# Graph convolutions of a four-layer graph network: row products folded into the left projection, both contexts in split passes, statistics by accumulation

## The chip, the cores and the metric

The kernel runs on one core of one Trainium2 chip. The metric is the device time of one execution in microseconds. The engines are named as the profile names them: PE is TensorE (matmuls), PEld its weight loads, DVE is VectorE, ACT is ScalarE, POOL is GpSimd, SP issues the DMAs. DVE and ACT can read PSUM, the memory that PE writes; everything else here lies in SBUF.

## The reference, cut to what matters

Sixty-four graphs of 128 nodes with 384 features pass through four layers, each followed by a residual and a layer norm. Layers 0 and 2 are attention. Layer 1 is a graph convolution done twice (two weight sets) and layer 3 the same convolution once. The convolution is, for each graph:

```python
u = jnp.einsum('bid,bjd->bij', h, h) / temper          # row products
a = jax.nn.softmax(u, axis=-1)
delta = a * adjacency_matrix
attn = delta / (jnp.sum(delta, axis=-1, keepdims=True) + 1e-10)
hl = h @ wl.T + b_l                                    # left, self, right projections
hs = h @ ws.T + b_s
hr = h @ wr.T + b_r
ctx = upper(attn) @ hl + diag(attn) * hs + lower(attn) @ hr
o = (ctx - mean) / sqrt(var + LN_EPS) * g + beta
h = relu(o)
```

After the second convolution of layer 1 and after layer 3 comes `x = layernorm(x + h)`. The first convolution has neither residual nor layer norm.

## The kernel before, in words

The program has five phases over DRAM tensors: attention, convolution, convolution, attention, convolution. The convolutions are phases 2, 3 and 5 (`ph["k"]` is 0, 1, 2 for them). Phase 2 has no residual (`ph["r"]` is None); phases 3 and 5 have one. Every phase is a loop of 32 pairs of graphs; g is 0 or 1 in a pair. Each engine has its own instruction list, written out by hand in a function `step(i, s)`, and the lists meet in semaphores (`wait_ge`, `then_inc`), so the order in which a function calls its helpers is the order on that engine.

Precision comes from splitting a float32 number x into a rounded part "hi" (type fp32r) and a rest "lo" = x - hi. A product then takes three fp32r passes: hi*hi, hi*lo, lo*hi. A plain float32 matmul is done by PE in two passes, which the trace shows as two records.

A convolution pair goes like this. PE multiplies the transposed rows hT with themselves in plain float32 (`products_of_rows`, L562), DVE takes the negated row maximum (L1105, L1112), ACT the exponential (L774), DVE multiplies by the adjacency matrix and sums (L1125), takes the diagonal (L1133) and the denominator (L1136). PE does three projections of nine passes for each graph (`project`, L580); DVE copies left and right out of PSUM with their bias (L1158), ACT the self part scaled by the diagonal (L790), to which POOL adds the scaled bias (L1387). PE transposes delta (L587), DVE masks it into an upper and a lower triangle (L1165). The context, triangle times projection, is done in split passes for graph 0 alone (L608): ACT makes the hi parts (L795, L799), POOL the lo part of the sides (L1392) and DVE that of delta (L1170). Graph 1 uses plain float32 (L598, L599) straight from the copies. DVE adds the self part (L1046) and the closing of the pair runs one step late: batch-norm statistics (L1051, L1057), the factor on POOL (L1358 to L1363), centre and gain (L1062), scale and shift (L1071), relu and residual (L1081), the second statistics (L853, L860), their factor on POOL (L1251, L1254) and the final scaling on DVE (L867). PE also transposes the next pair's rows (L366), ACT copies them twice (L765, L767), POOL makes their lo part (L1380).

Of the kernel before, what the change touches and what calls it, by code (L numbers as in the profile page):

```python
# [21 lines left out]
FP32 = mybir.dt.float32  # L22
# [13 lines left out]
def build(nc: bass.Bass, t, out: bass.AP):  # L36
# [43 lines left out]
    with ctx:  # L80
# [8 lines left out]
        most = [max(len(ph["weights"]) for ph in PHASES[s::2]) for s in range(2)]  # L89
        w_hi = [sb(f"w_hi{s}", [128, most[s], C, D], FP32R) for s in range(2)]  # L90
        w_lo = [sb(f"w_lo{s}", [128, most[s], C, D], FP32R) for s in range(2)]
        vec = [sb(f"vec{s}", [128, 5, D]) for s in range(2)]
# [6 lines left out]
        ln_eps = sb("ln_eps", [128, 1])  # L99
        x_in = [sb(f"x_in{s}", [128, 2, D]) for s in range(2)]  # L100
# [13 lines left out]
        xT_hi = sb("xT_hi", [128, C, G2], FP32R)  # L114
        xT_lo = sb("xT_lo", [128, C, G2], FP32R)
# [21 lines left out]
        hT = sb("hT", [128, C, G2])  # L137
        u_nmax = [sb(f"u_nmax{g}", [128, 1]) for g in range(2)]
# [12 lines left out]
        dT = [sb(f"dT{g}", [128, 2, N]) for g in range(2)]  # L151

        dT_hi = sb("dT_hi", [128, 2, N], FP32R)
        dT_lo = sb("dT_lo", [128, 2, N], FP32R)
        side_hi = sb("side_hi", [128, 2, D], FP32R)
        side_lo = sb("side_lo", [128, 2, D], FP32R)
# [9 lines left out]
        diag_bias = [room[g][6] for g in range(2)]  # L166
        c_stats = [sb(f"c_stats{g}", [128, 6]) for g in range(2)]
        c_mv = [sb(f"c_mv{g}", [128, 2]) for g in range(2)]
        c_rs = [sb(f"c_rs{g}", [128, 3]) for g in range(2)]
# [8 lines left out]
        U_BANKS = bank[4:6]  # L178
# [32 lines left out]
        hT_ready, hT_hi_ready, hT_lo_ready = sem("hT_ready"), sem("hT_hi_ready"), sem("hT_lo_ready")  # L211
        u_in_psum, u_nmax_ready, u_bias_ready, u_exp_ready = sem("u_in_psum"), sem("u_nmax_ready"), sem("u_bias_ready"), sem("u_exp_ready")
        delta_ready, diag_ready, den_ready, d_eps_ready = sem("delta_ready"), sem("diag_ready"), sem("den_ready"), sem("d_eps_ready")
        proj_in_psum = sem("proj_in_psum")
        self_ready, sides_ready = sem("self_ready"), sem("sides_ready")
        diag_bias_ready, biased_ready = sem("diag_bias_ready"), sem("biased_ready")

        sides_hi_ready, sides_lo_ready = sem("sides_hi_ready"), sem("sides_lo_ready")
# [4 lines left out]
        c_rs_step = sem("c_rs_step")  # L223
        c_gain_ready, c_out_ready = sem("c_gain_ready"), sem("c_out_ready")

        CONSTS = 7

        B_LEFT, B_RIGHT, GAIN, SHIFT, B_SELF = range(5)

# [1233 lines left out]
```

## Time and profile before

| | us |
|---|---|
| median of 3 runs | 2722.49 (2721.98 to 2723.7) |
| profiled execution, its own time | 2727.75 |
| span of its trace | 2726.0 |
| PE busy | 2615.0 (96%) |
| PEld busy | 2412.2 (88%) |
| DVE busy | 2392.4 (88%) |
| POOL busy | 1575.0 (58%) |
| ACT busy | 1503.7 (55%) |

Busy time overlaps between engines. A busy PE is not a PE at its peak: matmuls are pipelined and their ends are modelled, so the distance from one start to the next is the cost. The same holds for DVE and ACT: an instruction's shown length overlaps the next one's by about 0.08 to 0.1 us when they stand back to back. In the trace the first convolution runs from 602 to 1070 us, the second to 1547 us and the third from 2229 us to the end.

### The profile page before, as it was taken

The page shows a single profiled execution, that of the slowest core. Times are in us where ns is not written, and L with a number is a line of the kernel's source. Part 1 is how long each engine was busy: PE and PEld are TensorE (multiplying, and loading weights), DVE is VectorE, ACT ScalarE, POOL GpSimd, SP SyncE. Part 2 cuts the span into 40 slices and gives each one's busy share as a digit, 9 for nine tenths or more (in the row PEclk, how much of TensorE's full clock was granted, in tenths as well). Part 3 has the DMA queues.
Part 4 walks back from the last instruction along what each step waited for, and adds up shares of the span by engine and source line. Part 5 has one row for each costly group of instructions (what it writes and reads, how often), then busy time and mean ns, then how long its engine had stood idle before and what let it go on. Part 6 is the DMA issues. An engine that isn't in the chain of part 4 may idle for free.

```text
span 2726.0 us, 72772 instructions
## 1 busy us (share of the span) xinstructions
PE 2615.0 (96%) x21504; PEld 2412.2 (88%) x21504; DVE 2392.4 (88%) x5552; ACT 1503.7 (55%) x5201; POOL 1575.0 (58%) x2123
## 2 busy tenths in 40 slices
PE   7999999989999999999999899999999999999997
PEld 6999999979999999988888888989988988888887
DVE  5888888877777778999999999999999989999999
ACT  5777777765444444433334367666676653333433
POOL 2444444446555656666666556656656666666665
PEclk9999999999999999999999999999999999999999
DMA  4222222213212123222232221121122122222222
GB/s 130 66 77 77 77 69 69 74 61 113 67 62 67 62 67 116 88 79 94 77 96 77 91 92 58 58 77 58 58 67 67 58 73 77 93 80 89 84 85 65
DMA packets 177939, 210.98 MB, mean 77 GB/s; under 512 B 13776, under 2 KB 177872, under 8 KB 177872
## 3 DMA queue, kind: packets, MB, share of 16 engines
q1 hardware_dynamic: 177872, 210.16, 24.5%
q8 instruction: 33, 0.54, 0.1%
q14 instruction: 34, 0.28, 0.0%
HBM read 147.20 MB, written 62.91 MB: 77 GB/s over the span
## 4 chain that ended last, share of the span: by engine, by line
PE 49%; DVE 24%; issue 18%; POOL 6%; DVEq 1%; ACT 1%; DMA 0%; POOLq 0%; ACTq 0%; SPq 0%
PE score_psum L580 14%; PE bank L423 7%; PE bank L401 5%; PE score_psum L460 4%; PE bank L608 4%; POOL prob L1327 3%; PE score_psum L442 3%; DVE prob L1071 3%; DVE score L907 2%; PE bank L494 2%; PE bank L562 2%; PE bank L478 2%; DVE abs_max L926 2%; POOL y L1282 2%; PE bank L366 2%
## 5 line engine op out<-in xcount | busy, mean ns | idle before, releaser
L697 ACT ACTIVATE prob<-score,neg_max 128x128 f32<-128x128 f32 x1536 | 596.8, 394 | 300.2 <-DVE neg_max L916 300.2
L580 PE MATMUL score_psum<-w_hi,xT_hi 128*128 128x384 f32 x1728 | 598.9, 347 | 3.1 <-issue 3.1
L580 PE MATMUL score_psum<-w_hi,xT_lo 128*128 128x384 f32 x1728 | 581.8, 337 | 0.0
L580 PE MATMUL score_psum<-w_lo,xT_hi 128*128 128x384 f32 x1728 | 581.8, 337 | 0.0
L1392 POOL TENSOR_TENSOR side_lo<-score,side_hi 128x384 fp32r<-128x384 f32 x192 | 201.7, 1051 | 302.9 <-ACT side_hi L795 302.9
L401 PE MATMUL bank<-xT_hi,w_hi 128*128 128x256 f32 x1152 | 337.2, 293 | 12.6 <-DVE xT_lo L877 12.6
L580 PEld LDWEIGHTS score_psum<-w_hi,xT_hi 128*128 128x128 f32 x1728 | 324.9, 188 | 3.3 <-issue 3.3
L580 PEld LDWEIGHTS score_psum<-w_lo,xT_hi 128*128 128x128 f32 x1728 | 325.2, 188 | 0.0
L580 PEld LDWEIGHTS score_psum<-w_hi,xT_lo 128*128 128x128 f32 x1728 | 324.6, 188 | 0.0
L401 PE MATMUL bank<-xT_hi,w_lo 128*128 128x256 f32 x1152 | 322.8, 280 | 0.0
L401 PE MATMUL bank<-xT_lo,w_hi 128*128 128x256 f32 x1152 | 322.6, 280 | 0.0
L697 ACT ACTIVATION_READ_ACCUMULATOR prob<-score,neg_max 128x1 f32 x1536 | 295.0, 192 | 0.0
L907 DVE SCALAR_TENSOR_TENSOR score<-score_psum,s_add 128x768 f32<-128x768 f32 x256 | 243.7, 952 | 52.6 <-PE score_psum L442 48.4
L795 ACT ACTIVATE side_hi<-score 128x384 fp32r<-128x384 f32 x192 | 101.0, 526 | 291.9 <-DVE score L1158 291.9
L1387 POOL TENSOR_TENSOR score<-score,prob 128x384 f32<-128x384 f32 x192 | 219.8, 1145 | 59.9 <-ACT score L790 59.9
L916 DVE TENSOR_REDUCE neg_max<-score 128x6 f32<-128x768 f32 x256 | 242.5, 947 | 3.4
L401 PEld LDWEIGHTS bank<-xT_hi,w_hi 128*128 128x128 f32 x1152 | 217.5, 189 | 21.1 <-issue 13.9
L401 PEld LDWEIGHTS bank<-xT_lo,w_hi 128*128 128x128 f32 x1152 | 218.2, 189 | 0.0
L401 PEld LDWEIGHTS bank<-xT_hi,w_lo 128*128 128x128 f32 x1152 | 217.3, 189 | 0.0
L1380 POOL TENSOR_TENSOR xT_lo<-hT,xT_hi 128x384 fp32r<-128x384 f32 x192 | 202.6, 1075 | 25.3 <-ACT xT_hi L767 25.3
L460 PE MATMUL score_psum<-ident,prob 128*128 128x128 f32 x1536 | 198.8, 275 | 17.6 <-DVE score L907 10.1
L774 ACT ACTIVATE u_exp<-bank,u_bias 128x128 f32<-128x128 f32 x192 | 69.0, 363 | 258.6 <-DVE u_bias L1112 258.5
(114 smaller groups left out, 6778.0 us busy)
## 6 DMA issues: line engine op xcount, KB each, us to landing
between<-y_out SPq DMA_DIRECT2D x256, 192.0 KB, 1.9
x_in<-between SPq DMA_DIRECT2D x128, 384.0 KB, 3.9
x_res<-between SPq DMA_DIRECT2D x96, 384.0 KB, 3.4
adj_in<-in_adj SPq DMA_DIRECT2D x160, 128.0 KB, 3.1
x_in<-in_x SPq DMA_DIRECT2D x32, 384.0 KB, 3.3
x_res<-in_x SPq DMA_DIRECT2D x32, 384.0 KB, 3.3
out_dram<-y_out SPq DMA_DIRECT2D x64, 192.0 KB, 1.9
w_raw<-in_L_gnn_Wq SPq DMA_DIRECT2D x2, 576.0 KB, 5.8
```

The source lines that it names most:

```text
L401: last = nc.tensor.matmul(dst, w[a][:, weight, c, m * 128:(m + 1) * 128], xT[b][:, c, :], start=n == 0, stop=n == len(steps) - 1)
L423: last = nc.tensor.matmul(PROJ_BANKS[g][:, 0:D], xT[a][:, c, g * N:(g + 1) * N], w[b][:, 2, c, :], start=n == 0, stop=n == len(steps) - 1)
L460: last = nc.tensor.transpose(SCORE_BANKS[r][:, m * 128:(m + 1) * 128], prob[g][:, r, m, :], ident[:, :])
L580: last = nc.tensor.matmul(dst, xT[a][:, c, g * N:(g + 1) * N], w[b][:, weight, c, :], start=x == 0, stop=x == len(steps) - 1)
L608: last = nc.tensor.matmul(dst, d[a][:, x, :], h_of[b][:, x, :], start=z == 0, stop=z == len(steps) - 1)
L697: last = nc.scalar.activation(prob[g][:, r, m, :], score[g][:, r, m, :], ACT.Exp, bias=neg_max[g][:, hd:hd + 1], accum_out=p_sum[g][:, hd: ...
L795: nc.scalar.activation(side_hi[:, x, :], (h_left[0], h_right[0])[x], ACT.Copy).then_inc(sides_hi_ready, 1)
L907: nc.vector.scalar_tensor_tensor(score[g][:, rs, :, :].rearrange("p r m q -> p (r m) q"), score_psum[:, rs, 0:D], SCALE_L0 if ph["masked"] ...
L916: nc.vector.tensor_reduce(neg_max[g][:, half * H:(half + 1) * H], score[g][:, 2 * half:2 * half + 2, :, :].rearrange("p r m q -> p (r m) q ...
L1380: nc.gpsimd.tensor_tensor(xT_lo[:, :, cols], hT[:, :, cols], xT_hi[:, :, cols].bitcast(FP32), ALU.subtract).then_inc(hT_lo_ready, 1)
L1387: nc.gpsimd.tensor_tensor(h_self[g], h_self[g], diag_bias[g], ALU.add).then_inc(biased_ready, 1)
L1392: nc.gpsimd.tensor_tensor(side_lo[:, x, :], (h_left[0], h_right[0])[x], side_hi[:, x, :].bitcast(FP32), ALU.subtract).then_inc(sides_lo_re ...
```

## The change

- **Row products.** hT, its plain copy, is gone. For each graph the transposed rows lie beside the left weight in one tile (`hx`), so that one matmul of 512 columns gives the row products (128) and the left projection (384), in nine split passes (`rows_and_left`).
- **Softmax input.** DVE copies the row products out of PSUM negated and scaled, with the row minimum accumulated, in one instruction; ACT reads that copy.
- **Projections.** DVE does all three copies with bias, self included; the scaled self bias and its addition on POOL are gone. The diagonal scales the self part inside the context sum.
- **Contexts.** Both graphs take split passes. So there are four `side_lo` on POOL for each pair, four `side_hi` on ACT, two `dT_hi` on ACT and two `dT_lo` on DVE.
- **Rows of the next pair.** One copy on ACT instead of two; their lo part moves from POOL to DVE.
- **Statistics.** The sums come with the instructions that write the rows (`accum_out`), the squares from an ACT pass with the negated mean as bias, the negated mean and the factors from POOL for both graphs at once. The final scaling moves from DVE to ACT.

The diff, cut to its core:

```diff
-                def products_of_rows(I, g):
-                    pe.wait_ge(hT_ready, n + 1)
-                    for c in range(C):
-                        cols = hT[:, c, g * N:(g + 1) * N]
-                        last = nc.tensor.matmul(U_BANKS[g][:, 0:N], cols, cols, start=c == 0, stop=c == C - 1)
+                def rows_and_left(I, g, first):
+                    pe.wait_ge(hT_hi_ready, n + 1)
+                    pe.wait_ge(hT_lo_ready, n + 1)
+                    for x, (a, b, c) in enumerate(steps):
+                        last = nc.tensor.matmul(LU_BANKS[g][:, :], x_of(a, ws, c, g), hx[b][ws][:, c, g * N:g * N + D + N],
+                                                start=x == 0, stop=x == len(steps) - 1)
...
                 def context(I, g, first):
-                    if g == 1:
-                        nc.tensor.matmul(dst, dT[g][:, 0, :], h_left[g], start=True, stop=False)
-                        nc.tensor.matmul(dst, dT[g][:, 1, :], h_right[g], start=False, stop=True).then_inc(ctx_in_psum, 1)
-                        return
+                    pe.wait_ge(dT_hi_ready, n + 1)
+                    pe.wait_ge(dT_lo_ready, n + 1)
+                    for x, (hi_ready, lo_ready) in enumerate(((left_hi_ready, left_lo_ready), (right_hi_ready, right_lo_ready))):
+                        pe.wait_ge(hi_ready, n + 1)
+                        pe.wait_ge(lo_ready, n + 1)
+                        for z, (a, b) in enumerate(passes):
+                            last = nc.tensor.matmul(CTX_BANKS[g][:, 0:D], d[a][:, g, x, :], h_of[b][:, g, x, :], ...)
...
 (ScalarE)
+                    if cph:
+                        square_context(cph, ci, 0)
+                        square_context(cph, ci, 1)
+                    exp_u(I, 0)
+                    left_high(I, 0)
+                    exp_u(I, 1)
+                    left_high(I, 1)
+                    if resid:
+                        square_result(cph, ci, 0)
+                        square_result(cph, ci, 1)
+                    right_high(I, 0)
+                    split_weights(p + 1, split_here(i))
+                    delta_high(I, 0)
+                    delta_high(I, 1)
+                    if cph:
+                        for g in range(2):
+                            (normalise if resid else relu)(cph, ci, g)
+                    right_high(I, 1)
+                    if not is_last(i):
+                        opening_xT(J, 0)
+                        opening_xT(J, 1)
...
+            def normalise(ph, i, g):
+                act.wait_ge(y_factor_step, 4 * A + 4)
+                nc.scalar.activation(y_out[g], y[g], ACT.Identity, bias=y_shift[:, g:g + 1], scale=y_scale[:, g:g + 1])
...
 (VectorE)
+                nc.vector.scalar_tensor_tensor(c_sum[g], h_self[g], d_diag[g][:, 0:1], CTX_BANKS[g][:, 0:D],
+                                               ALU.mult, ALU.add, accum_out=c_total[:, g:g + 1]).then_inc(c_sum_ready, 1)
+                nc.vector.tensor_scalar(u_neg[g][:, :], U_BANKS[g], -SCALE_GCN, None, ALU.mult, ALU.min,
+                                        accum_out=u_bias[g][:, 0:1]).then_inc(u_ready, 1)
...
 (GpSimd)
+                def step(i, s):
+                    if cph:
+                        context_mean(cph, ci)
+                        context_factor(cph, ci, 1 - s)
+                    side_low(I, 0, 0)
+                    side_low(I, 1, 0)
+                    if cph and cph["r"] is not None:
+                        result_mean(cph, ci)
+                    side_low(I, 0, 1)
+                    if cph and cph["r"] is not None:
+                        result_factor(cph, ci)
+                    side_low(I, 1, 1)
```

The order on ACT, pair 1 of the second convolution (phase 3), before. `score` and `prob` are the spaces in which the projections and closing rows lie, 0 and 1 the graph:

```order
L774 ACTIVATE u_exp0,u_sum0<-bank4,u_bias0 128x128
L774 ACTIVATE u_exp1,u_sum1<-bank5,u_bias1 128x128
L795 ACTIVATE side_hi<-score0 128x384
L782 ACTIVATE prob0<-vec0,d_diag0 128x384
L782 ACTIVATE prob1<-vec0,d_diag1 128x384
L795 ACTIVATE side_hi<-score0 128x384
L790 ACTIVATE score0<-score_psum,d_diag0 128x384
L799 ACTIVATE dT_hi<-dT0 128x256
```

The same pair now, from the squares of the context on:

```order
L785 ACTIVATE prob0,c_ssq<-score0,c_nm 128x384
L785 ACTIVATE prob0,c_ssq<-score1,c_nm 128x384
L825 ACTIVATE u_exp0,u_sum0<-u_neg0,u_bias0 128x128
L832 ACTIVATE side_hi<-score0 128x384
L825 ACTIVATE u_exp1,u_sum1<-u_neg1,u_bias1 128x128
L832 ACTIVATE side_hi<-score1 128x384
L793 ACTIVATE prob1,y_ssq<-y,y_nm 128x384 x2
L838 ACTIVATE side_hi<-score0 128x384
...
L844 ACTIVATE dT_hi<-prob0 128x256
L844 ACTIVATE dT_hi<-prob1 128x256
L800 ACTIVATE y_out<-y,y_shift,y_scale 128x384 x2
L838 ACTIVATE side_hi<-score1 128x384
```

Before, ACT did nothing for the closing of the last pair here; now two squares stand ahead of the exponentials, two more ahead of the first right side_hi, and the final scaling ahead of the last side_hi.

The order on POOL in the same place, before:

```order
L1392 TENSOR_TENSOR side_lo<-score0,side_hi 128x384 x2
L1387 TENSOR_TENSOR score0<-score0,prob0 128x384
L1251 TENSOR_TENSOR y_var<-y_mv,ln_eps 128x1
L1254 TENSOR_TENSOR y_rstd<-y_var,minus_half 128x1
L1251 TENSOR_TENSOR y_var<-y_mv,ln_eps 128x1
L1254 TENSOR_TENSOR y_rstd<-y_var,minus_half 128x1
L1387 TENSOR_TENSOR score1<-score1,prob1 128x384
```

And now:

```order
L1432 TENSOR_TENSOR side_lo<-score0,side_hi 128x384
L1432 TENSOR_TENSOR side_lo<-score1,side_hi 128x384
L1400 TENSOR_TENSOR y_nm<-y_total,less_inverse 128x2
L1432 TENSOR_TENSOR side_lo<-score0,side_hi 128x384
L1407 TENSOR_TENSOR y_ssq_eps<-y_ssq,ln_eps_total 128x2
L1410 TENSOR_TENSOR y_root<-y_ssq_eps,minus_half 128x2
L1413 TENSOR_TENSOR y_scale<-y_root,root_total 128x2
L1415 TENSOR_TENSOR y_shift<-y_scale,y_nm 128x2
L1432 TENSOR_TENSOR side_lo<-score1,side_hi 128x384
```

The last side_lo, which graph 1's context waits for, stands behind the factors of the result.

The order on DVE now, same pair, from the start of the step:

```order
L1092 SCALAR_TENSOR_TENSOR score1,c_total<-score1,d_diag1,bank7 128x384
L1100 SCALAR_TENSOR_TENSOR prob0<-score0,c_nm,vec0 128x384
L1100 SCALAR_TENSOR_TENSOR prob1<-score1,c_nm,vec0 128x384
L1148 TENSOR_SCALAR u_neg0,u_bias0<-bank4 128x128
L1154 TENSOR_TENSOR score0<-bank4,vec0 128x384
L1175 SCALAR_TENSOR_TENSOR delta0,d_sum0<-u_exp0,adj_in1 128x128
L1183 SCALAR_TENSOR_TENSOR d_on_diag0,d_diag0<-delta0,ident 128x128
L1187 SCALAR_TENSOR_TENSOR d_den<-u_sum0,d_sum0 128x1
L1110 SCALAR_TENSOR_TENSOR prob0<-prob0,c_factor,vec0 128x384
L1148 TENSOR_SCALAR u_neg1,u_bias1<-bank5 128x128
L1154 TENSOR_TENSOR score1<-bank5,vec0 128x384
L1121 SCALAR_TENSOR_TENSOR y,y_total<-prob0,x_res0 128x384
```

It goes on with delta, diagonal and denominator of graph 1, then L1110 and L1121 of graph 1, and only then the first right copy. Before, the copies of the projections stood between the parts of the closing, and the closing ended at the end of the step.

## Rows read from the trace of the kernel before

**Rows 1.** Busy time by stretch: PE, PEld, DVE, ACT, POOL, clock, DMA share, GB/s.
```profile
700.00:1000.00 300.00, 300.00 (x1798) 287.00 (x1797) 225.02 (x721) 143.63 (x366) 176.62 (x256) 1.00 0.20 66
1150.00:1500.00 350.00, 338.46 (x1926) 306.78 (x1925) 339.30 (x965) 137.31 (x345) 225.36 (x368) 1.00 0.27 86
```
**Rows 2.** Timeline of PE, one pair, first convolution: start us, length, engine, line.
```profile
1000.15 1.50 PE L562 MATMUL bank<-hT 128*128 128x128 f32 x12
...
1001.67 0.34 PE L580 MATMUL score_psum<-w_lo,xT_hi 128*128 128x384 f32 x1
...
1006.09 0.34 PE L580 MATMUL score_psum<-w_hi,xT_lo 128*128 128x384 f32 x1
...
1012.22 0.82 PE L366 MATMUL score_psum<-ident,x_in 128*128 128x128 f32 x6
1012.88 0.81 PE L598 MATMUL bank<-score,dT 128*128 128x384 f32 x2
...
1014.17 1.50 PE L562 MATMUL bank<-hT 128*128 128x128 f32 x12
1015.42 0.42 PE L580 MATMUL score_psum<-w_hi,xT_hi 128*128 128x384 f32 x1
```
**Rows 3.** Timeline of PE, second convolution: starts of two pairs, two apart.
```profile
1301.32 1.50 PE L562 MATMUL bank<-hT 128*128 128x128 f32 x12
...
1331.83 1.50 PE L562 MATMUL bank<-hT 128*128 128x128 f32 x12
```
**Rows 4.** Timeline of PE in the second attention: matmuls of 256 columns.
```profile
1700.11 0.28 PE L401 MATMUL bank<-xT_hi,w_hi 128*128 128x256 f32 x1
...
1702.82 0.28 PE L401 MATMUL bank<-xT_hi,w_lo 128*128 128x256 f32 x1
```
**Rows 5.** Timeline of DVE, one step of the second convolution.
```profile
1303.81 0.14 DVE L1112 TENSOR_SCALAR u_bias<-u_nmax 128x1 f32<-128x1 f32 x1
...
1304.80 0.29 DVE L1125 SCALAR_TENSOR_TENSOR delta<-u_exp,adj_in 128x128 f32<-128x128 f32 x1 [0.46 <-ACT u_exp L774]
...
1306.57 1.91 DVE L1062 SCALAR_TENSOR_TENSOR prob<-score,c_mv,vec 128x384 f32<-128x384 f32 x2
1308.40 0.61 DVE L1071 SCALAR_TENSOR_TENSOR prob<-prob,c_rs,vec 128x384 f32<-128x384 f32 x1
1308.93 0.55 DVE L1158 TENSOR_TENSOR score<-score_psum,vec 128x384 f32<-128x384 f32 x1
1309.40 0.54 DVE L1081 SCALAR_TENSOR_TENSOR y<-prob,x_res 128x384 f32<-128x384 f32 x1
...
1310.20 1.34 DVE L1071 SCALAR_TENSOR_TENSOR prob<-prob,c_rs,vec 128x384 f32<-128x384 f32 x1
```
**Rows 6.** Timeline of POOL, the same step.
```profile
1306.98 1.08 POOL L1392 TENSOR_TENSOR side_lo<-score,side_hi 128x384 fp32r<-128x384 f32 x1 [1.42 <-ACT side_hi L795]
1310.11 1.01 POOL L1392 TENSOR_TENSOR side_lo<-score,side_hi 128x384 fp32r<-128x384 f32 x1 [2.05 <-ACT side_hi L795]
```
**Rows 7.** Timeline of ACT, the same step.
```profile
1304.12 0.37 ACT L774 ACTIVATE u_exp<-bank,u_bias 128x128 f32<-128x128 f32 x1 [3.27 <-DVE u_bias L1112]
1304.38 0.19 ACT L774 ACTIVATION_READ_ACCUMULATOR u_exp<-bank,u_bias 128x1 f32 x1
...
1306.38 0.53 ACT L795 ACTIVATE side_hi<-score 128x384 fp32r<-128x384 f32 x1 [1.46 <-DVE score L1158]
```
**Rows 8.** Groups of the whole trace: busy us, mean ns, idle before.
```profile
L782 ACT ACTIVATE prob<-vec,d_diag 128x384 f32<-128x384 f32 x192 | 106.4, 602 | 0.0
L1264 POOL TENSOR_TENSOR y_rstd<-y_var,minus_half 128x2 f32<-128x2 f32 x64 | 47.2, 738 | 11.2 <-POOL y_var L1260 6.4
L1358 POOL TENSOR_TENSOR c_rs<-c_mv,d_eps 128x1 f32<-128x1 f32 x192 | 40.2, 210 | 5.7 <-DVE c_mv L1057 5.7
```
**Rows 9.** Timelines of POOL and DVE side by side, first convolution.
```profile
1003.10 0.55 POOL L1360 TENSOR_TENSOR c_rs<-c_rs,minus_half 128x1 f32<-128x1 f32 x1
1003.12 0.32 DVE L1133 SCALAR_TENSOR_TENSOR d_on_diag<-delta,ident 128x128 f32<-128x128 f32 x1
```

More of the change, by code:

```diff
@@ L150, in build @@
         d_sign = [sb(f"d_sign{s}", [128, 2]) for s in range(2)]
[L151 to L156, printed above, removed]
+        dT_hi = sb("dT_hi", [128, 2, 2, N], FP32R)
+        dT_lo = sb("dT_lo", [128, 2, 2, N], FP32R)
+        side_hi = sb("side_hi", [128, 2, 2, D], FP32R)
+        side_lo = sb("side_lo", [128, 2, 2, D], FP32R)
         room = [[t[g][:, :, :, :].rearrange("p r m q -> p (r m q)")[:, n * D:(n + 1) * D] for t in (score, prob) for n in range(4)]
@@ L165, in build @@
         c_out = [room[g][5] for g in range(2)]
[L166 to L169, printed above, removed]
+        dT = [room[g][7][:, 0:2 * N].rearrange("p (x q) -> p x q", x=2) for g in range(2)]
+        squares, y_squares = room[0][6], room[1][6]
+        c_total, c_nm, c_ssq, c_var, c_rstd, c_factor = [sb(f"c_{name}", [128, 2]) for name in ("total", "nm", "ssq", "var", "rstd", "factor")]
+        y_total, y_nm, y_ssq, y_ssq_eps, y_root, y_scale, y_shift = [sb(f"y_{name}", [128, 2]) for name in (
+            "total", "nm", "ssq", "ssq_eps", "root", "scale", "shift")]
         score_psum = ctx.enter_context(nc.psum_tensor("score_psum", [128, 4, 512], FP32))
@@ new lines, in rows_and_left @@
+                    hold(pe, dT_ready, n - 1)
+                    if first and g == 0:
+                        await_weight(0)
+                    steps = [(a, b, c) for c in range(C) for a, b in passes]
+                    for x, (a, b, c) in enumerate(steps):
+                        last = nc.tensor.matmul(LU_BANKS[g][:, :], x_of(a, ws, c, g), hx[b][ws][:, c, g * N:g * N + D + N],
+                                                start=x == 0, stop=x == len(steps) - 1)
+                    last.then_inc(left_in_psum, 1)
@@ new lines, in project @@
+                def project(I, g, which, first):
+                    n = 2 * I + g
+                    weight, free, in_psum = ((1, right_ready, right_in_psum), (2, self_ready, self_in_psum))[which]
+                    if g == 1:
+                        hold(pe, free, n - 1)
+                    if first and g == 0:
+                        await_weight(weight)
+                    dst = RING_BANKS[2 * g + which][:, 0:D]
+                    steps = [(a, b, c) for c in range(C) for a, b in passes]
+                    for x, (a, b, c) in enumerate(steps):
+                        last = nc.tensor.matmul(dst, x_of(a, ws, c, g), w_of(b, ws, weight)[:, c, :],
+                                                start=x == 0, stop=x == len(steps) - 1)
+                    last.then_inc(in_psum, 1)
@@ L809, in step, with right_high @@
-                def step(i, s, main=True):
+                    act.wait_ge(left_ready, n + 1)
+                    hold(act, ctx_in_psum, n - 1)
+                    nc.scalar.activation(side_hi[:, g, 0, :], h_left[g], ACT.Copy).then_inc(left_hi_ready, 1)
+                def right_high(I, g):
+                    n = 2 * I + g
+                    act.wait_ge(right_ready, n + 1)
+                    hold(act, ctx_in_psum, n - 1)
+                    nc.scalar.activation(side_hi[:, g, 1, :], h_right[g], ACT.Copy).then_inc(right_hi_ready, 1)
@@ L1206, in step @@
[L1206 to L1215 removed]
+                    copy_self(I, 0)
+                    delta_low(I, 0)
+                    delta_low(I, 1)
```

521 lines of the change are left out of this document (242 added, 279 removed).

## The prediction

> **What bounds the kernel now.** I read the busy times by stretch first. In the first convolution PE is busy for 300 of 300 us and DVE for 225; in the second DVE is busy for 339 of 350 us and PE for 338 [rows 1]. So the convolution without residual goes at PE's pace, and the two with residual at DVE's. Next the timeline of PE: the pairs of the first convolution start 14.02 us apart (1000.15 to 1014.17) [rows 2], those of the second 15.26 us apart (30.51 us for two) [rows 3]; the third repeats that. About 31 steps of the first kind and 62 of the second close a pair with all its parts, and the change touches only these. 31 x 14.02 + 62 x 15.26 = 1381 us of the 2726 us span. The attentions keep their work.
>
> **PE's work in a pair.** A matmul of 384 columns costs (1006.09 - 1001.67) / 25 = 0.177 us [rows 2], one of 256 columns (1702.82 - 1700.11) / 23 = 0.118 us [rows 4]. On that line 512 columns cost 0.236 us; the bounds are 0.177 (the added columns free) and 0.30 (twice the step from 256 to 384). Removed: the row products, 1.25 us (1014.17 to 1015.42), and two left projections, 18 x 0.177 = 3.19 us. Added: 18 x 0.236 = 4.25 us. Graph 1's context took 1.29 us in plain float32 (1012.88 to 1014.17) [rows 2] and takes 6 x 0.177 = 1.06 us in split passes. Sum: 14.02 - 0.19 - 0.23 = 13.6 us. With the bounds of the 512 columns it is 12.5 to 14.75. If PE were the limit everywhere, the gain would be 31 x 0.42 + 62 x 1.66 = 116 us. I don't expect it, because of the chain below.
>
> **DVE's work in a pair.** Back to back, a copy from PSUM costs 0.47 us (1308.93 to 1309.40), a scale with a pointer operand 0.53 (1308.40 to 1308.93), the residual 0.46 (its 0.54 less the overlap), and I take 0.22 for a 128-column instruction of 0.29 [rows 5]. Now in a pair with residual: context sum, centre, scale, two each, 6 x 0.53; residual 2 x 0.46; eight copies out of PSUM (six projections, two row lo parts) 8 x 0.47; delta, diagonal, denominator 2 x 0.54; the rest (row products, masks, lo parts of delta, small ones) about 2.1. That is 11.0 us. The final scaling and four batch-norm passes are gone. DVE alone is no longer the limit.
>
> **The lock between DVE and POOL.** The first of two L1062 starts at 1306.57 [rows 5] and takes its 0.53 us. The second falls into POOL's side_lo (1306.98 to 1308.06) [rows 6], and the two together last to 1308.40: it cost 1.30 us. L1071 does so again: 1.34 us against 0.61, begun at 1310.20 within POOL's 1310.11 to 1311.12, and it ends 0.42 us after POOL does. All of these read two tensors in SBUF. I take it that such an instruction waits for the whole of a wide POOL operation. A small POOL operation does not do this: the diagonal (L1133) ran in 0.32 us inside the 0.55 us of L1360 [rows 9]. The Trainium skill ("SBUF — State Buffer", section "SBUF: two separate sides") says the shared port pair goes to whoever starts first, for the whole instruction. For wide ones the rows agree. Taken word for word it would hold for the small ones too; that is a rival below.
>
> **The chain of a step with residual.** Zero is the start of rows_and_left for graph 0, which on PE follows graph 1's context of the last pair. Handovers between engines cost 0.04 to 0.23 us: 1303.95 to 1304.12, ACT's read of the sum ending 1304.57 to delta at 1304.80 [rows 5, 7], side_hi ending 1306.91 to side_lo at 1306.98 [rows 6, 7]. Times below are the ends.
>
> - Context sum of graph 1: 0.2 handover, 0.53, 0.08 for reading the sum: 0.8. POOL's negated mean (0.21 [rows 8]) and handovers: 1.15. Two centres: 2.2.
> - PE has row products and left of graph 0 at 9 x 0.236 + 0.2 = 2.3. From the start of that copy to the start of delta go 0.22 + 0.08, 0.17, ACT's 0.45, 0.23: 1.15 us [rows 5, 7]. Delta starts at 3.45, the diagonal ends at 3.9.
> - ACT squares two contexts meanwhile. Its pass with a pointer takes 0.60 [rows 8], with the read of the sum 0.60 back to back: 2.5. POOL's factor is 0.21, 0.74, 0.21 and gaps [rows 8]: 3.85. There side_lo of graph 0 starts and holds until 4.9. The denominator and scale of graph 0, both with two SBUF tensors, wait: 5.5 instead of 4.5.
> - Copies of graph 1, residual 0: 6.65; delta 1 could not start before (5.5 + 1.15). Diagonal 1: 7.1. ACT's side_hi of graph 1 ends at 6.9, so POOL holds from 6.95 to 8.0. Denominator, scale 1, residual 1: 9.05 instead of about 8.2.
> - Behind it stands a chain over ACT and POOL alone: mean of the result 9.4; two squares, 10.7; right side_hi of graph 0 (0.53 [rows 7]) 11.2; its side_lo, 12.35; result_factor, four small operations with 0.74 for the power [rows 8], 13.95; two final scalings on ACT, 15.0; right side_hi of graph 1, 15.5; its side_lo, 16.65. Only then can graph 1's context end its right half, three passes: 17.2.
>
> The orders shown above make each link: ACT has the scalings ahead of the last side_hi, POOL the factor ahead of the last side_lo. PE is ready for that half at about 13.5, so it idles 3 us in each pair. Before, graph 1's context read the copies directly, and nothing of the closing stood ahead of it. 62 x (17.2 - 15.26) = +120 us.
>
> **The step without residual.** The same up to 8.0; scale 1 8.6 (no residual, but delta 1 waits for the same exponential), right copy of graph 0 9.1, its side_hi 9.7 and side_lo 10.8. DVE's lo part of delta waits for that and ends at 11.1, graph 1's right copy at 11.9, side_hi 12.5, side_lo 13.6, three passes 14.2. Against 14.02: 31 x 0.2 = +6 us, with bounds of -13 (PE's pace) and +31 (one lock more).
>
> **The rest.** The end of the program closes one pair as a chain. It gains batch-norm passes and loses to squares, one more small operation and the handovers: I put +2 us, within 5 either way. The moving operand of the attention's projections now comes in two blocks of 128; no row of a strided one is here. I take 0, and as the upper bound 5% of it: 32 pairs x 2 phases x 54 matmuls x 0.118 us = 408 us [rows 4], so 20 us.
>
> **Sum.** 120 + 6 + 2 = +128 us. The profiled execution has 2727.75 us, 1.75 beyond its span and 0.2% above the median; on it the sum is 2856, on the median of 2722.49 it is 2850. I forecast 2850 us.
>
> **The rivals.**
> - *No lock in the new places* (POOL comes a little later than I reckon, and DVE is through). The 1.9 us of waits go: 15.3 us with residual, and PE's 13.6 without. 62 x 0.04 - 31 x 0.42 = -11: 2711 us. For it: both waits hang on overlaps of a few tenths. Against it: the waiting instructions last 0.6 to 1 us, and POOL is free to start just there. Chance 0.10, of it 0.06 beyond 0.2% faster.
> - *One lock of the two*: 16.2 us, 62 x 0.95 + 2 = +61: 2785 us. Chance 0.15.
> - *PE's pace everywhere* (the other side). The place is residual 1: the links behind it take 17.2 - 9.05 = 8.1 us, so a period of 13.6 needs it at 5.5 us after the start of the pair. Its DVE work alone is 6.7 us. It decides only if my links are too long by a quarter, all of them. 2722 - 116 = 2606 us. What speaks for it is DVE's 11.0 us and the removal of its passes. Chance 0.08.
> - *Small POOL operations hold too.* Delta 0 at 3.45 would wait for the factor until 3.85, and at times be caught by side_lo behind it: +0.4 to 0.9 us in 93 steps, 37 to 84 us, 2910 us. Against it: the 0.32 us of L1133 [rows 9]. Chance 0.07.
>
> **How the numbers follow.** My forecast has 0.60, with its own range of 2815 to 2890 (0.5 us either way on the 17.2, which has some twenty handovers and lengths in it, is 31 us). Left out of the range are the first and third rival, 0.18 together: 2755 to 2900. About 0.2%, 5 us, is what a measurement of this kernel tells from no change. Faster by more: 0.08 + 0.06 = 0.14. Within: 0.05. Slower: 0.81.
>
> **What would show it.** Right: starts of pairs about 17 us apart in the second and third convolution and 14 in the first; PE idle ahead of the fourth context pass of graph 1, put down to POOL's side_lo; ACT waiting for the result factor; L1110 of 1.3 us in place of 0.61. A 512-column matmul each 0.236 us. Wrong: PE without idle time in the convolutions (the chain is shorter than reckoned), L1110 all near 0.6 (no lock), or attention steps that have grown.

## The result, and the profile after

The changed kernel takes 2997.71 us (2995.95 to 2999.31, 4 runs) against 2722.3 us before: a ratio of 1.101, interval 1.099 to 1.103. It is 275 us slower. The forecast was 2850 us with 2900 as its upper end: the direction holds, the size does not.

| profiled execution | before | after |
|---|---|---|
| span, us | 2726.0 | 2994.1 |
| mean pair of the first convolution | 14.01 | 14.27 |
| of the second | 15.26 | 19.51 |
| of the third | 15.27 | 19.44 |
| part from the last pair of phase 3 to the first of phase 5 (the second attention) | 696.5 | 703.2 |

The pairs are measured from one start of the row products to the next, over the inner pairs of each phase (the first few and the last of a phase differ). Of the 268 us by which the span grew, the second convolution holds 122.1 and the third 123.7, the first 8.3, the attentions with their edges 9.3, the end 4.7. The engines' totals in the page of the changed kernel:

```profile
PE 2653.6 (89%) x20544; PEld 2394.4 (80%) x20544; DVE 2395.8 (80%) x5584; ACT 1659.2 (55%) x5681; POOL 1298.8 (43%) x1806
```

No engine is full where the time is. By stretch, in the changed kernel (columns as in [rows 1], the granted clock after POOL's count; the first two stretches are those of [rows 1], the others lie in one pair of the second convolution):

```profile
700.00:1000.00 300.00, 292.75 (x1558) 261.25 (x1557) 262.62 (x780) 145.72 (x379) 114.42 (x171) 1.00 0.20 64
1150.00:1500.00 350.00, 273.20 (x1310) 240.25 (x1309) 248.10 (x725) 147.70 (x396) 125.20 (x232) 0.91 0.21 67
...
1410.50:1413.60 3.10, 1.19 (x7) 0.68 (x5) 1.04 (x4) 1.96 (x5) 1.00 (x1) 1.00 0.51 143
1414.60:1417.60 3.00, 3.00 (x8) 2.32 (x7) 1.22 (x3) 1.42 (x4) 1.11 (x4) 0.50 0.45 134
1418.00:1422.60 4.60, 4.60 (x26) 4.30 (x25) 4.09 (x15) 1.90 (x6) 1.55 (x2) 1.00 0.00 0
```

PE is busy for 273 of 350 us, where it was 338, and DVE for 248, where it was 339. PE waits for two things there:

```profile
PE bank L621 <- ACT dT_hi L844: 46.1, 18, 2.6
PE bank L621 <- POOL side_lo L1432: 30.7, 18, 1.9
```

That is about 4.3 us of idle time in each of 18 pairs. The first of these lines names the wrong engine. PE waits there for dT_hi and for dT_lo together, and dT_lo, the low part of delta on DVE, comes last: it is caught by POOL's side_lo. In the pair whose timeline stands below:

```profile
1426.89 0.70 ACT L844 ACTIVATE dT_hi<-prob 128x256 fp32r<-128x256 f32 x2
1427.06 1.00 POOL L1432 TENSOR_TENSOR side_lo<-score,side_hi 128x384 fp32r<-128x384 f32 x1 [2.14 <-ACT side_hi L838]
1427.32 1.35 DVE L1215 TENSOR_TENSOR dT_lo<-prob,dT_hi 128x256 fp32r<-128x256 f32 x2 [0.97 <-ACT dT_hi L844]
```

One L1215 takes 0.41 us alone; here the first of the two ends at 1428.34, and PE starts at 1428.58.

The last three stretches by clock above, from 1410.50 on, follow one another in time and show what I had not reckoned with. The granted clock is shown as a share of full speed, 1.00 for the 2.4 GHz level and 0.50 for the 1.2 GHz level. In the first of them PE idles for 1.9 of 3.1 us at the full clock; in the next one it is busy throughout, with the left projection that all later work of the pair waits for, and the granted clock is 0.50; then it is 1.00 again. The timeline of the changed kernel, one pair (start, length, engine, line; the pair starts at 1413.67 and the next at 1433.52):

```profile
1413.67 0.49 PE L585 MATMUL bank<-hx_hi 128*128 128x512 f32 x1
...
1415.05 0.63 PE L585 MATMUL bank<-hx_lo,hx_hi 128*128 128x512 f32 x1
1415.47 0.63 PE L585 MATMUL bank<-hx_hi,hx_lo 128*128 128x512 f32 x1
...
1417.53 0.29 DVE L1148 TENSOR_SCALAR_CACHE_REDUCE u_neg<-bank 128x128 f32<-128x128 f32 x1 [1.47 <-PE bank L585]
...
1418.98 1.03 POOL L1432 TENSOR_TENSOR side_lo<-score,side_hi 128x384 fp32r<-128x384 f32 x1 [1.22 <-ACT side_hi L832]
1419.08 1.08 DVE L1183 SCALAR_TENSOR_TENSOR d_on_diag<-delta,ident 128x128 f32<-128x128 f32 x1
...
1424.39 0.08 DVE L1121 DVE_READ_ACCUMULATOR y<-prob,x_res 128x1 f32 x1
1424.72 0.20 POOL L1400 TENSOR_TENSOR y_nm<-y_total,less_inverse 128x2 f32<-128x2 f32 x1 [1.60 <-DVE y L1121]
1425.12 0.62 ACT L793 ACTIVATE prob<-y,y_nm 128x384 f32<-128x384 f32 x1 [3.11 <-POOL y_nm L1400]
...
1428.58 0.41 PE L621 MATMUL bank<-side_hi,dT_hi 128*128 128x384 f32 x1 [2.41 <-ACT dT_hi L844]
...
1429.98 1.30 ACT L800 ACTIVATE y_out<-y,y_shift,y_scale 128x384 f32<-128x384 f32 x2 [2.38 <-POOL y_shift L1415]
1431.77 1.00 POOL L1432 TENSOR_TENSOR side_lo<-score,side_hi 128x384 fp32r<-128x384 f32 x1 [1.91 <-ACT side_hi L838]
1432.92 0.41 PE L621 MATMUL bank<-side_hi,dT_hi 128*128 128x384 f32 x1 [1.87 <-POOL side_lo L1432]
```

The chain runs as forecast from the residual's sum at 1424.47 over y_nm, squares, factor, scalings and the last side_lo to PE. A 512-column matmul at the low level starts 0.42 us after the one before (1415.05 to 1415.47), and the first copy out of PSUM comes 3.86 us into the pair, where 2.3 was reckoned.

Not every pair is like this one. The next pair starts at 1433.52 behind the same two waits (2.41 and 1.87 us), and its first matmuls go at full clock:

```profile
1433.52 0.39 PE L585 MATMUL bank<-hx_hi 128*128 128x512 f32 x1
1433.74 0.40 PE L585 MATMUL bank<-hx_lo,hx_hi 128*128 128x512 f32 x1
...
1435.89 0.29 DVE L1148 TENSOR_SCALAR_CACHE_REDUCE u_neg<-bank 128x128 f32<-128x128 f32 x1
...
1452.38 0.63 PE L585 MATMUL bank<-hx_hi 128*128 128x512 f32 x1
```

Its copy starts at 2.37 us and it lasts 18.86 us. Of the 62 steps with residual, 40 have the late copy (after 3 us) and last 19.7 us in the mean; 18 of the other 22 last 18.5 to 18.9.

### The profile page after: what moved, and what is told of

It is laid out like the page before. It is cut to its first block and busy times, and to the rows that moved or that the text cites. A ratio compares the mean times of both kernels' runs of the same rounds, so it can differ in the third digit from the quotient of the medians.

```text
span 2994.1 us, 71104 instructions
## 1 busy us (share of the span) xinstructions
PE 2653.6 (89%) x20544; PEld 2394.4 (80%) x20544; DVE 2395.8 (80%) x5584; ACT 1659.2 (55%) x5681; POOL 1298.8 (43%) x1806
## 5 line engine op out<-in xcount | busy, mean ns | idle before, releaser
L1432 POOL TENSOR_TENSOR side_lo<-score,side_hi 128x384 fp32r<-128x384 f32 x384 | 394.9, 1028 | 598.2 <-ACT side_hi L838 362.1
L599 PE MATMUL score_psum<-w_hi,hx_hi 128*128 128x384 f32 x1152 | 395.3, 343 | 0.0
L599 PE MATMUL score_psum<-w_hi,hx_lo 128*128 128x384 f32 x1152 | 387.4, 336 | 0.0
L599 PE MATMUL score_psum<-w_lo,hx_hi 128*128 128x384 f32 x1152 | 386.6, 336 | 0.0
L585 PE MATMUL bank<-hx_hi 128*128 128x512 f32 x576 | 257.2, 447 | 12.7 <-issue 8.6
L585 PE MATMUL bank<-hx_lo,hx_hi 128*128 128x512 f32 x576 | 251.9, 437 | 0.0
L585 PE MATMUL bank<-hx_hi,hx_lo 128*128 128x512 f32 x576 | 251.0, 436 | 0.0
L599 PEld LDWEIGHTS score_psum<-w_lo,hx_hi 128*128 128x128 f32 x1152 | 216.7, 188 | 3.8
L599 PEld LDWEIGHTS score_psum<-w_hi,hx_hi 128*128 128x128 f32 x1152 | 216.4, 188 | 3.8
L599 PEld LDWEIGHTS score_psum<-w_hi,hx_lo 128*128 128x128 f32 x1152 | 216.2, 188 | 0.0
L478 PE MATMUL score_psum<-ident,prob 128*128 128x128 f32 x1536 | 198.4, 275 | 15.6 <-DVE score L947 10.7
```

What stands on the lines that cost most here:

```text
L478: last = nc.tensor.transpose(SCORE_BANKS[r][:, m * 128:(m + 1) * 128], prob[g][:, r, m, :], ident[:, :])
L585: last = nc.tensor.matmul(LU_BANKS[g][:, :], x_of(a, ws, c, g), hx[b][ws][:, c, g * N:g * N + D + N], start=x == 0, stop=x == len(steps) - 1)
L599: last = nc.tensor.matmul(dst, x_of(a, ws, c, g), w_of(b, ws, weight)[:, c, :], start=x == 0, stop=x == len(steps) - 1)
L1432: nc.gpsimd.tensor_tensor(side_lo[:, g, x, :], (h_left[g], h_right[g])[x], side_hi[:, g, x, :].bitcast(FP32), ALU.subtract).then_inc(lo_re ...
```

## The experiments

Unless said otherwise an experiment is the changed kernel with one edit, and a pair is the mean of the second and third convolution (19.5 us in the changed kernel). Each kernel of experiments 1 to 5 was run once. The kernel before took 2725.5 us on the chip of the first kernel of experiments 1, 2, 3 and 4, and 2728.5 on that of the other four.

**1. Keeping PE busy.** 24 matmuls of 128 columns, read by nobody, stand ahead of each context in the convolutions with residual.

```diff
+                    if ph["r"] is not None:
+                        filler(g, 24)
                     pe.wait_ge(dT_hi_ready, n + 1)
```

> The changed kernel, with 24 extra matmuls of 128 columns ahead of each context in the two convolutions with residual; they write PSUM columns that nobody reads and stand where PE waits. Theory A (the chain idles PE, its granted clock then drops to half, and the left projection at half clock, which is on the chain, takes 3.9 us in place of 2.3): the clock returns to about 1.00 in these phases and the pair falls from 19.5 to about 18.0 us, the whole to about 2910 us. Theory B (the 2.2 us a pair beyond my 17.2 are only lengths and locks that I set too low): the clock may rise, but the pair stays at 19.5 us or grows, 3000 us or more.

Measured: 2977.27 us, 18.9 us a pair, granted clock 1.00 from 1200 to 1500 us: between the two forecasts (about 2910 us with the clock as the cause, 3000 or more without). The fillers take 2.7 us a time and delay some passes themselves, so the same with fourteen:

> As the run with 24 extra matmuls ahead of each context, with 14. There they took 0.113 us each, 2.7 us in all, and held the left passes of graph 1 back by about 0.5 us. Theory A (clock): 14 of them take 1.6 us and hold nothing back; if that still keeps the clock near 1.00, the pair with residual is 18.3 us and the whole 2940 us; if the clock falls again the pair goes back toward 19.5. Theory B (clock without effect): 19.5 us a pair at any clock.

Measured: 2950.91 us, 18.5 us a pair. In this kernel's timeline (the pair starts at 1401.60, the next at 1420.11) the left projection goes at full clock and the copy out of PSUM starts 2.48 us in:

```profile
1404.00 0.39 PE L585 MATMUL bank<-hx_lo,hx_hi 128*128 128x512 f32 x1
1404.08 0.29 DVE L1154 TENSOR_SCALAR_CACHE_REDUCE u_neg<-bank 128x128 f32<-128x128 f32 x1
1404.22 0.39 PE L585 MATMUL bank<-hx_hi,hx_lo 128*128 128x512 f32 x1
...
1410.97 0.08 DVE L1127 DVE_READ_ACCUMULATOR y<-prob,x_res 128x1 f32 x1
...
1411.69 0.62 ACT L799 ACTIVATE prob<-y,y_nm 128x384 f32<-128x384 f32 x1 [3.11 <-POOL y_nm L1406]
...
1416.24 0.20 POOL L1421 TENSOR_TENSOR y_shift<-y_scale,y_nm 128x2 f32<-128x2 f32 x1
1418.35 1.02 POOL L1438 TENSOR_TENSOR side_lo<-score,side_hi 128x384 fp32r<-128x384 f32 x1 [1.91 <-ACT side_hi L844]
1419.51 0.41 PE L627 MATMUL bank<-side_hi,dT_hi 128*128 128x384 f32 x1 [0.45 <-POOL side_lo L1438]
```

More work on PE makes the kernel 47 us faster. The inner pairs lose 1.0 us each; the first pair of each of the two phases got longer (13.8 to 16.6 us and 15.1 to 19.5), which takes 7 us of the gain back. So the low clock costs some 55 us. The changed kernel's own trace says the same: in its 40 pairs with a late copy, the copy comes 55 us later in total than the 2.43 us of this kernel, and its pairs without that delay last the same 18.5 us as these. The chain at full clock is 18.5 us, not 17.2.

**2. The two left side_lo on POOL.** One column in place of 384, which leaves out the left side's low part.

```diff
+                    cols = slice(0, 1) if x == 0 else slice(0, D)
```

> The changed kernel, with POOL's side_lo of the two left sides cut from 384 columns to 1 (the rest of the lo part stays zero, so the left context loses its third pass's value). Theory A: DVE's diagonal and scale no longer wait for POOL; each was held by about 0.8 us twice a step, so the pair with residual falls by about 1.7 us to 17.8, and with PE idling less perhaps by 2.2; the whole 2860 to 2895 us. Rival (the lock is not on the chain, ACT and POOL alone set it): under 0.3 us a pair, 2980 us or more.

Measured: 2831.81 us, 17.1 a pair, clock 0.98. The diagonal's group in the changed kernel, in the whole trace (busy, mean ns):

```profile
L1183 DVE SCALAR_TENSOR_TENSOR d_on_diag<-delta,ident 128x128 f32<-128x128 f32 x192 | 148.6, 774 | 6.7
```

and in this one:

```profile
L1183 DVE SCALAR_TENSOR_TENSOR d_on_diag<-delta,ident 128x128 f32<-128x128 f32 x192 | 56.3, 293 | 6.7
```

A pair lost 2.4 us, where 1.7 was expected, or 2.2 with PE idling less, and the whole is below the expected 2860. Taking off the 1.0 of the clock, which came back with it, leaves 1.4 to 1.5 for two locks of 0.8 us each (1.08 against 0.29): that split rests on the fill runs and was not measured apart.

**3. The order on ACT and POOL.** Right side_hi of graph 1 and the copies of the next rows ahead of the final scaling, side_lo ahead of the factor. The edit, shortened:

```diff
+                    right_high(I, 1)
+                    (opening_xT of J, twice)
                     (normalise or relu, twice)
-                    right_high(I, 1)
-                    (opening_xT of J, twice)
+                    side_low(I, 1, 1)
                     result_factor(cph, ci)
-                    side_low(I, 1, 1)
```

> The changed kernel with two moves: ScalarE does the final scaling (or relu) of the last pair after the last right side_hi and the copies of the next rows, and POOL makes the last side_lo ahead of the result factor. Theory A (order on ACT and POOL puts the closing ahead of graph 1's context): the pair with residual falls to 16.0 to 17.0 us, the whole to about 2840 us, and the clock rises. Rival (engine work or the lock alone sets the pair): 19 us or more a pair, 2970 us or more.

Measured: 2894.47 us, 17.3 and 17.8 a pair, against an expected 16 to 17. The granted clock is 0.99 from 1200 to 1500 us and 0.90 from 2300 to 2600, so the longer pairs of the third convolution are again those at the lower clock. The last half of graph 1's context no longer waits. PE now has one wait, 2.85 us a time, which the profile puts down to dT_hi:

```profile
PE bank L621 <- ACT dT_hi L844: 59.6, 21, 2.9
```

In the timeline it is a chain of two parts. ACT's two squares of the result stand ahead of dT_hi and wait for the residual; then dT_lo is caught by side_lo, which costs 0.6 us more (1.36 us for two, against 0.41 each alone):

```profile
1307.92 0.71 ACT L844 ACTIVATE dT_hi<-prob 128x256 fp32r<-128x256 f32 x2
1308.09 1.00 POOL L1432 TENSOR_TENSOR side_lo<-score,side_hi 128x384 fp32r<-128x384 f32 x1 [2.13 <-ACT side_hi L838]
1308.35 1.36 DVE L1215 TENSOR_TENSOR dT_lo<-prob,dT_hi 128x256 fp32r<-128x256 f32 x2 [0.94 <-ACT dT_hi L844]
1309.59 0.41 PE L621 MATMUL bank<-side_hi,dT_hi 128*128 128x384 f32 x1 [2.85 <-ACT dT_hi L844]
```

**4. Graph 1's context in plain float32 again.** Its three high parts on ACT, two side_lo on POOL and the low part on DVE go with it. The edit, shortened:

```diff
+                    if g == 1:
+                        nc.tensor.matmul(dst, dT[g][:, 0, :], h_left[g], start=True, stop=False)
+                        nc.tensor.matmul(dst, dT[g][:, 1, :], h_right[g], start=False, stop=True).then_inc(ctx_in_psum, 1)
+                        return
```

> The changed kernel with graph 1's context again in plain float32 from the copies (no side_hi, side_lo, dT_hi, dT_lo for graph 1); the order is otherwise kept. Theory A: one lock less (0.9 us) and the last side_hi and side_lo gone from the chain (1.6 us), but the scalings still stand ahead of the copies of the next rows, which take 1.2 us more to the start of the pair: about 17.5 us a pair with residual, 2870 us. Rival (the split passes of graph 1 are the whole cause): the pair returns to 15.3 us or less, 2730 us. First convolution 14.0 us a pair in both.

Measured: 2824.45 us, 17.0 a pair, between the two forecasts (17.5 and 15.3). So some 175 of the 275 us hang on this part; the rest of the change still costs 100 us. Part of both is the clock, which is 0.95 here. With the final scaling behind the copies of the next rows as well (the ACT half of experiment 3):

> The changed kernel with graph 1's context in plain float32 and the final scaling after the copies of the next rows. Theory A: nothing of the result's closing stands ahead of what PE waits for any more; what is left is DVE with one lock, then the first right side (squares of the result stand ahead of it on ScalarE): relu at 9.5, right side at 12.5, context 13.1, next pair at 15.3: about 15.3 to 15.8 us a pair, 2730 to 2760 us. Rival (the lock and DVE's work set it): 17 us a pair as without the move, 2820 us.

Measured: 2762.05 us, 15.95 a pair, just above the expected range of 2730 to 2760. The two gains overlap: about 2.0 for the order (with its POOL half) and 2.5 for the context, 3.5 together; the clock's share can be won back only once.

**5. A new order with everything kept.** DVE takes delta and diagonal of graph 1 ahead of the residual of graph 0, and both masks ahead of the closing of graph 1; ACT takes all high parts of the sides and of delta ahead of the squares of the result; the final scaling comes one step late. The new orders, in words:

```text
(ScalarE)  exp_u, left_high of 0; normalise of the pair before; exp_u, left_high of 1;
           right_high 0; delta_high 0, 1; right_high 1; square_result 0, 1; opening_xT 0, 1
(GpSimd)   side_low x4 ahead of result_mean and result_factor
```

> The changed kernel reordered: ScalarE makes the right side_hi and delta's hi parts before the squares of the result, and does the final scaling one step later; POOL makes all side_lo before mean and factor of the result; DVE takes scale and residual of graph 1 after the masks and the second right copy, so that fewer two-input instructions meet a side_lo. Theory A: no pair waits for the closing; PE's own 13.6 us a pair, with 0.4 more where the squares delay the copies of the next rows: 14.0 us with residual, 13.6 without, the whole about 2635 us, clock near 1.00. Rival (split passes of both graphs need more of ScalarE and POOL than a pair of 14 us gives): 15.3 us or more, 2720 us or more.

Measured: 2898.04 us, 17.8 a pair against 14.0 expected, with a granted clock of 0.91. PE's wait has moved to the turn of the pair, where its row products wait for the next rows' low part (total us, times, longest):

```profile
PE bank L593 <- DVE hx_lo L1155: 54.8, 20, 2.8
```

ACT has the squares of the result ahead of the copies of the next rows, and they wait for POOL's mean. With those two exchanged, and the result's factor at the head of POOL's next step (again in words):

```diff
-(ScalarE)  square_result 0, 1; opening_xT 0, 1
+(ScalarE)  opening_xT 0, 1; square_result 0, 1
+(GpSimd)   result_factor of the last pair behind context_mean
```

> As the reordered kernel, with the squares of the result behind the copies of the next rows on ScalarE and the result's factor at the start of the next step on POOL. Theory A: PE's 13.6 us in every pair, the whole about 2610 us; or up to 0.5 us a pair more where the two factors in a row delay the scale of graph 0: 2640 us. Rival: no better than the reordered kernel without this move.

Measured: 2728.36 us, 15.0 a pair, clock 1.00: the time of the kernel before on that chip (2728.53), with everything that the change adds. The expected 13.6 us was missed. PE still waits for L1155, ahead of which DVE has the context sum of graph 0, and locks fall on the diagonal (0.8 us) and on the residual (0.7 us); what each costs was not tried apart. In this kernel's timeline, one pair:

```profile
1331.83 1.02 POOL L1447 TENSOR_TENSOR side_lo<-score,side_hi 128x384 fp32r<-128x384 f32 x1 [0.58 <-ACT side_hi L840]
1331.91 1.09 DVE L1198 SCALAR_TENSOR_TENSOR d_on_diag<-delta,ident 128x128 f32<-128x128 f32 x1
...
1337.42 1.06 POOL L1447 TENSOR_TENSOR side_lo<-score,side_hi 128x384 fp32r<-128x384 f32 x1 [1.72 <-ACT side_hi L846]
1337.63 1.26 DVE L1136 SCALAR_TENSOR_TENSOR y<-prob,x_res 128x384 f32<-128x384 f32 x1
...
1339.30 0.60 DVE L1107 SCALAR_TENSOR_TENSOR score<-score,d_diag,bank 128x384 f32<-128x384 f32 x1
1339.83 1.01 DVE L1155 TENSOR_TENSOR hx_lo<-score_psum,hx_hi 128x384 fp32r<-128x384 f32 x2
```

**6. The turn of the pair, and both together.** Three kernels, each timed in three rounds beside the kernel before (2722.81 us, 2719.79 to 2726.01): the last order with the low part of the next rows ahead of graph 0's context sum (e11); the last order with graph 1's context plain (e9); all three edits (e10).

```diff
-                    sum_context(ph, i, 0)
                     opening_lo(J, 0)
                     opening_lo(J, 1)
+                    sum_context(ph, i, 0)
```

> The eighth kernel (all passes in hi/lo for both graphs, the new order) with the low half of the next input ahead of the sum of graph 0's context on VectorE. In the eighth kernel TensorE waited at the turn of a pair from 14.04 us (the sum) to 15.12 us (the low half). Theory: a pair loses about 0.5 us, 62 x 0.5 = 31 us, 2697 us (2680 to 2715). The rival: the low half waits for ScalarE's high half of the same input, which the order leaves as late as before, and nothing is gained: 2728 us, within 5.

Measured: 2696.77 us (2696.27 to 2700.88), ratio 0.990 (0.989 to 0.992), 14.5 a pair, as expected. In the first convolution, with every context in split passes, it goes at 13.62 us a pair.

> Graph 1's context goes back to plain float32 (as in the fourth kernel) and the order of the eighth kernel is kept (the early halves of ScalarE and GpSimd ahead of the closing work, the final scaling one step late). Theory of a chain with locks: two of GpSimd's four 1.03 us subtractions go, and with them the locks on the second diagonal block and on the second result's rectification, and the left projection keeps the full clock; the pair falls from the eighth kernel's 15.0 us to 14.0 to 14.4, the pace of TensorE plus one plain context, so 62 x 0.8 = 50 us less: 2680 us (2655 to 2700), below the kernel before. The rival (TensorE's own work and the turn at the pair's end bound the eighth kernel already, and the plain context only trades cheap passes for dear ones): 15.0 us a pair or more, 2725 or over.

Measured: 2632.49 us (2632.22 to 2639.33), ratio 0.968 (0.966 to 0.969), 13.64 a pair in the steady part of all three convolutions, below the expected range of 2655 to 2700.

> As the kernel before it in this set, and VectorE computes the low half of the next pair's input ahead of the sum of graph 0's context, so that TensorE's next left projection does not wait behind that sum. If the turn of the pair (sum, then low half, 1.1 us) is on the chain, a pair loses a further 0.3 to 0.6 us, 2650 us (2630 to 2690). The rival (TensorE itself ends last at the turn): the same time as without it, within 5 us.

Measured: 2633.75 us (2631.17 to 2638.42): the rival's answer, nothing gained. By stretch, e9:

```profile
700.00:1000.00 300.00, 300.00 (x1586) 268.65 (x1585) 246.26 (x793) 122.70 (x330) 74.30 (x132) 1.00 0.21 67
1150.00:1450.00 300.00, 300.00 (x1586) 268.68 (x1585) 269.10 (x881) 154.62 (x419) 110.14 (x243) 1.00 0.30 96
```

and the first convolution of e11:

```profile
700.00:1000.00 300.00, 299.99 (x1631) 275.98 (x1630) 260.78 (x816) 148.55 (x399) 124.51 (x176) 1.00 0.21 67
```

PE is busy for 300 of 300 us in both kinds of convolution of e9. So PE's pace is 13.62 us with graph 1's context in split passes and 13.64 with it plain: the split passes buy nothing here. The kernel that beats both keeps the row products in the left projection and the accumulated statistics, leaves graph 1's context plain, and orders ACT, DVE and POOL anew.

## Why the prediction was right and wrong

**Right.** PE's pace of 13.6 us (13.62 in the first convolution of e11, where nothing else is in the way); a 512-column matmul reckoned at 0.236 us stands 0.22 to 0.24 us from the next at full clock; the step without residual, forecast 14.2, measured 14.27; the chain and its last three links, with the idle time ahead of graph 1's last context half put down to POOL's side_lo, in the words of the forecast. Experiments 3 and 4 cut that chain at two places, and at each PE's wait for that side_lo was gone. Inside the 13.6, the 0.23 us that graph 1's split context was to save did not come: 13.62 us with it, 13.64 without.

**Wrong: the 17.2 us of the step with residual.** It measured 19.5. The second and third convolutions grew by 245.8 us where 120 was forecast, which is 126 of the 140 us missed (268 measured on the span, 128 forecast); the attentions hold 9 of the rest, the end and the first convolution 5. The 126 us have two parts, 47 to 55 us of clock and 70 to 80 us of links. The table gives the ends of the chain in us from the start of the pair:

| end of | forecast | fourteen fillers | changed kernel |
|---|---|---|---|
| PE's left projection (start of the copy) | 2.3 | 2.48 | 3.86 |
| residual of graph 1 | 9.05 | 9.45 | 10.80 |
| two squares (sum read) | 10.7 | 11.54 | 12.90 |
| right side_lo of graph 0 | 12.35 | 13.04 | 14.39 |
| factor of the result | 13.95 | 14.84 | 16.19 |
| final scalings | 15.0 | 16.26 | 17.61 |
| last side_lo | 16.65 | 17.77 | 19.10 |
| next pair | 17.2 | 18.51 | 19.85 |

- *The first step that failed is "PE has row products and left of graph 0 at 9 x 0.236 + 0.2 = 2.3".* The forecast itself said that PE would idle 3 us in each pair, and then priced PE's next work at full clock. All of PE's rows of the convolutions that it used came from stretches in which the granted clock was 1.00 [rows 1]. Behind idle time it was 0.50, a 512-column matmul took 0.42 us, and the copy started 1.4 us later in this pair, about 1.0 in the mean. This slow stretch lies at the head of the chain, so nothing hides it. The fillers won back 47 us, and the changed kernel's own trace puts the delay at 55. The Trainium skill ("TensorE: Matmul & The Clock Gate", section "Back-to-back issue gap") gives the gap of a single isolated matmul as the columns over 1.2 GHz at the low level, and over 2.4 GHz plus 2.5 ns at the high one, 427 and 216 ns for 512. The runs agree at the low level with 0.42 to 0.43 us; at the high one they show 0.22 to 0.24.
- *The second and larger step that failed is the chain from the residual on, "the links behind it take 17.2 - 9.05 = 8.1 us".* I had 8.15 us from the residual to the next pair; it is 9.05 in both columns of runs. The mean and two squares take 2.1 us instead of 1.65: a square with its sum costs 0.74 us from start to start (1425.12 to 1425.86), not 0.60, since the row of L782 [rows 8] has no accumulator to read, and the read does not hide. The result's factor is 1.8 instead of 1.6, the two scalings 1.42 with their handover instead of 1.05, the last three passes 0.75 instead of 0.55. The two steps with a side_lo came out shorter, 1.5 instead of 1.65. With 0.4 us ahead of the residual this makes 1.3 us a pair, 80 us, more than the half microsecond that I had allowed either way.
- *The victim of the lock was another.* I had the denominator and scale of graph 0 caught. In the second and third convolutions of the changed kernel it is mostly the diagonal, 1.08 us in place of 0.29 (100 of 128 are over 0.8 us); in the pair with fillers it is the denominator of graph 0 and the diagonal of graph 1. Since all of them stand in one line on DVE, it costs the same whichever is caught, about 0.8 us. The check that I had named, L1110 at 1.3 us, came true in the first convolution (38 of 62 are over 0.8 us) but in only 8 of 126 in the other two, so it could not have told a lock from none there. A third lock, on dT_lo (L1215), was not in the forecast; it is off the critical chain of the changed kernel and on it in experiment 3.
- *Attention.* The edges and both attentions grew by 9.3 us together, within the 20 allowed; what of it the strided operand is was not tried.
- *Two slips in the working that change nothing.* The shortest handover in the rows named is 0.07 us, not 0.04, and the rival with one lock comes to 2783 us by its own sum, not 2785.

**The rivals.** Fewer locks than two, or PE's pace everywhere, would have needed pairs of 13.6 to 16.2: excluded by 19.5 and by two diagonals of 1.08 us in one pair. Small POOL operations did not hold delta. In the changed kernel 53 deltas start within POOL's power operation on two columns, and each takes 0.29 us, as elsewhere; one of them, in the first convolution:

```profile
799.41 0.69 POOL L1388 TENSOR_TENSOR c_rstd<-c_var,minus_half 128x2 f32<-128x2 f32 x1
800.01 0.29 DVE L1175 SCALAR_TENSOR_TENSOR delta<-u_exp,adj_in 128x128 f32<-128x128 f32 x1 [0.44 <-ACT u_exp L825]
```

PE's pace everywhere did come, at 13.64 us, but only in experiment 6 and by another way than its condition in the forecast (links a quarter shorter): with fewer links and another order.

**What stays open.** Why the clock fell in some pairs and not in others behind the same waits. How much of the clock's loss belongs to the first wait of PE (dT_hi and dT_lo) and how much to that for side_lo: the clock is 0.98 in experiment 2, where 1.0 and 1.9 us of waits remain, and 0.95 in experiment 4 with one of 1.8 and a shorter one at the turn of the pair (6.8 us in nine pairs). Where the 0.4 us ahead of the residual comes from was not followed up. How the last 100 us of experiment 4 share out between the accumulated squares and the new order of the closing was not tried apart; that the order of e9, with graph 1's context plain, gives it all back and 90 us more is shown.

## What to carry to other kernels

Where a forecast itself says that PE will idle, the work behind the idle time is to be priced at both clock levels, and the difference belongs on the chain if the chain starts with PE. A long chain over several engines needs a wider range than half a microsecond: of its eight steps here six were longer than reckoned, by 0.2 to 0.4 us, and two were shorter by 0.15. Where an engine waits for several semaphores, each of them is to be looked up in the timeline, since the profile may name one that was done long before. Work that waits late in the step (statistics of a result, its scaling) goes behind everything that the next matmuls need on the same engine: the order alone was worth 270 us here (2997.71 to 2728.36, the second a single run), with no instruction less and the clock's 55 us in it.

## What the runs showed of the hardware

- Behind two waits of PE of 2.4 and 1.9 us in a pair the granted clock was 0.50 at the head of the next pair in 40 of 62 cases and full in the others, and 28 useless matmuls a pair in those waits made the kernel 47 us faster.
- A DVE instruction of 128 columns with two SBUF operands took 1.08 us under a POOL operation of 1.03 us, and 0.29 where POOL was idle; one of a single column (the denominator) took 0.97 instead of 0.15, in the kernel with fourteen fillers:

```profile
1405.85 0.97 DVE L1193 SCALAR_TENSOR_TENSOR d_den<-u_sum,d_sum 128x1 f32<-128x1 f32 x1
```

- The wait between DVE and POOL goes both ways. In e9 POOL's power on two columns took 1.06 us where it met two 384-column operations of DVE, and 0.69 two microseconds later:

```profile
1351.37 1.06 POOL L1429 TENSOR_TENSOR y_root<-y_ssq_eps,minus_half 128x2 f32<-128x2 f32 x1
...
1353.29 0.69 POOL L1407 TENSOR_TENSOR c_rstd<-c_var,minus_half 128x2 f32<-128x2 f32 x1
```
